# Counting node degrees by two 56-wide one-hots, and looking up three of sixteen tiles of the first layer on TensorE

### What is the reference?

```python
h = jnp.maximum(_layernorm(x, axis=-1), 0.0)
# first layer, d = 16
src, dst = edge_index
xs, xd = h[src], h[dst]
def reflection(a, b):
    t = relu(concatenate([a, b], axis=1) @ W1.T + b1)
    return t @ W2.T + b2
def householder(v):
    vn = v / maximum(norm(v, axis=1, keepdims=True), 1e-12)
    return eye(d)[None] - 2.0 * vn[:, :, None] * vn[:, None, :]
F_s, F_d = householder(reflection(xs, xd)), householder(reflection(xd, xs))
L_sd = -einsum('eki,ekj->eij', F_s, F_d)
deg = zeros(n).at[src].add(1).at[dst].add(1)
r = 1.0 / sqrt(maximum(deg, 1e-05))
coef = r[src] * r[dst]
msg_s = coef[:, None] * einsum('eij,ej->ei', L_sd, xd)
msg_d = coef[:, None] * einsum('eji,ej->ei', L_sd, xs)
out = relu(h - zeros_like(h).at[src].add(msg_s) - zeros_like(h).at[dst].add(msg_d))
x = x + out
...
```

### Which lines change?

The count splits a node number by 56 in place of 112, so that both one-hots are 56 wide, in steps of 32 tiles instead of 16. The count table (56 by 2 x 56) is copied to SBUF and brought back to the old layout (112 by 2 x 28) by two small products.

In the first layer POOL gathers 13 tiles of a chunk instead of 16. For the other three DVE compares the low digits with four ranges (`columns`), PE multiplies a table of 16 channels and the inverse root of the degree, split into two fp16 terms, with these one-hots (`pick0`, 8 products of 384 columns, between the second and the third group of a scatter), DVE keeps the wanted of seven high digits (`keep_high0`), PE folds the 119 rows to 17 channels for each tile (`fold0`, 3 small fp32 products, ahead of a scatter's wait), and ACT copies the rows into the gather's buffer ahead of the pack (`put_in0`). The digits are read back from DRAM by a DMA for each chunk.

```diff
-DC = 16
+DC = 32
 DI = 4
-DU = 10
+DU = 2
+Q = 56
 BT = 160
 BLOCKS = TILES // BT
 BP = BT // (2 * CT)
-PT = {1: 4, 2: 9, 3: 3}
+STEPS = TILES // DC
+assert STEPS % DU == 1
+PT = {0: 3, 1: 4, 2: 9, 3: 3}
...
+        unused = stat_h[:, :, 2:4, :, :].rearrange("p s a k t -> p s (a k t)")
+        L0 = B * PT[0] * EP
+        oht = {0: unused[0:NP, :, 0:L0].rearrange("p s (b e) -> p s b e", b=B),
+               1: part_of(hid16, 0, (2, B, PT[1] * EP))} | {
             n: part_of(dig_p.bitcast(F16), 0, (2, B, PT[n] * EP)) for n in (2, 3)}
-        lob = {1: part_of(packed16, 0, (2, 2, PT[1] * EP))} | {
+        lob = {0: unused[0:HR, :, L0:L0 + 2 * PT[0] * EP].rearrange("p s (q e) -> p s q e", q=2),
+               1: part_of(packed16, 0, (2, 2, PT[1] * EP))} | {
             n: part_of(dig_g.bitcast(F16), 0, (2, 2, PT[n] * EP)) for n in (2, 3)}
+        masked0 = part_b[:, :, :, :].rearrange("p q c t -> p (q c t)").bitcast(F32)[0:HR, 0:PT[0] * EP]
+        p_picked0 = p_pick[0:HR, 0:PT[0] * EP]
+        p_folded0 = p_pick[0:EP, PT[0] * EP:PT[0] * (EP + CR)]
...
-                gather_chunks(0, table0, (0,), lambda s, t, d: gat[:, s, t, 0:R0], CT)
+                gather_chunks(0, table0, (0,), lambda s, t, d: gat[:, s, t, 0:R0], CT - PT[0])
...
+                def put_in0(s, chunk):
+                    act.wait_ge(s_folded[0], chunk + 3)
+                    act.wait_ge(s_gfree[0], chunk + 1)
+                    nc.scalar.activation(gat[:, s, CT - PT[0]:CT, 0:CR],
+                                         p_folded0.rearrange("p (t c) -> p t c", c=CR),
+                                         ACT.Copy, scale=1.0 / SCALE16).then_inc(s_put_in[0], 1)
                 def pack(i, s):
-                    act.wait_ge(s_gat[0][s], (i + 1) * (CT * 16))
+                    put_in0(s, 2 * i + s)
+                    act.wait_ge(s_gat[0][s], (i + 1) * ((CT - PT[0]) * 16))
+                    act.wait_ge(s_put_in[0], 2 * i + s + 2)
...
+            def digit_onehots(s, step, at):
+                dve.wait_ge(s_cnt_mm, step + 1)
+                for d in range(2):
+                    for out, digit in zip(digits(s), (place, group)):
+                        last = v.tensor_tensor(out[:, d], digit[:, d, at].rearrange("p (o t) -> p o t", t=DI)
+                                               .unsqueeze(2).to_broadcast((EP, DC // DI, Q, DI)),
+                                               iota_kt[:, :, :].unsqueeze(1)
+                                               .to_broadcast((EP, DC // DI, Q, DI)), ALU.is_equal)
+                last.then_inc(s_cnt_oh, 1)
             dve.sem_inc(s_cnt_mm, 2)
-            with dve.Fori(0, TILES // DC // DU) as i:
+            with dve.Fori(0, STEPS // DU) as i:
                 for s in range(DU):
-                    dve.wait_ge(s_cnt_mm, DU * i + s + 1)
-                    a, b = digits(s % 2)
-                    at = bass.ds(i * (DU * DC) + s * DC, DC)
-                    for d in range(2):
-                        for out, digit, k in ((a, place, NP), (b, group, G)):
-                            last = v.tensor_tensor(out[:, d], digit[:, d, at].rearrange("p (o t) -> p o t", t=DI)
-                                                   .unsqueeze(2).to_broadcast((EP, DC // DI, k, DI)),
-                                                   iota_kt[:, 0:k, :].unsqueeze(1)
-                                                   .to_broadcast((EP, DC // DI, k, DI)), ALU.is_equal)
-                    last.then_inc(s_cnt_oh, 1)
+                    digit_onehots(s, DU * i + s, bass.ds(i * (DU * DC) + s * DC, DC))
+            digit_onehots(0, STEPS - 1, slice((STEPS - 1) * DC, STEPS * DC))
...
+            dve.wait_ge(s_node, node_step["counted"])
+            v.tensor_copy(accs[0:Q, 0:2 * Q], p_a[0:Q, 0:2 * Q]).then_inc(s_counted, 1)
             dve.wait_ge(s_node, node_step["degrees"])
-            c.link(v.tensor_copy(degs[:, :, :], p_a[0:NP, 0:2 * G].rearrange("p (d g) -> p d g", d=2)))
+            c.link(v.tensor_copy(degs[:, :, :], p_d[0:NP, 0:2 * G].rearrange("p (d g) -> p d g", d=2)))
...
                 step(v.tensor_tensor(m[:, :, :, :], m[:, :, :, :], mt[:, :, :, :], ALU.subtract), 13)
+                look_ahead()
...
+                def split_rows0():
+                    capped = stat[:, 0, :]
+                    c.link(v.tensor_scalar(capped, rows0[:, :, C], SCALE16, None, ALU.min))
+                    by_lo = rows0[:, :, 0:C].rearrange("p (h b) c -> p b h c", b=B)
+                    root_by_lo = capped.rearrange("p (h b) -> p b h", b=B)
+                    high, low = (tabs_r[:, :, q, :].rearrange("p b (h c) -> p b h c", c=CR) for q in range(2))
+                    for b in range(B):
+                        v.tensor_scalar(high[:, b, :, 0:C], by_lo[:, b], SCALE16, None, ALU.mult)
+                        last = v.tensor_copy(high[:, b, :, C], root_by_lo[:, b])
+                    c.link(last)
+                    for b in range(B):
+                        v.scalar_tensor_tensor(low[:, b, :, 0:C], by_lo[:, b], SCALE16, high[:, b, :, 0:C],
+                                               ALU.mult, ALU.subtract)
+                        last = v.tensor_tensor(low[:, b, :, C], root_by_lo[:, b], high[:, b, :, C], ALU.subtract)
+                    c.link(last)
+                def keep_high0(s, chunk):
+                    dve.wait_ge(s_picked[0], chunk + 3)
+                    dve.wait_ge(s_folded[0], chunk + 2)
+                    v.scalar_tensor_tensor(masked0, lob[0][:, s, 1, :], high_r[:, 0:1], p_picked0,
+                                           ALU.is_equal, ALU.mult).then_inc(s_masked[0], 1)
...
+                columns(0, 0, 0, 0, range(B))
+                columns(0, 0, 1, 1, range(B))
+                keep_high0(0, 0)
+                keep_high0(1, 1)
...
+                    if more:
+                        columns(0, i + 1, s, chunk + 2, range(B))
+                    messages0(c, s, chunk, packed[:, s, :, 0, :], packed[:, s, :, 1, :],
+                              rs[:, s, :].unsqueeze(2).to_broadcast((EP, CT, C)),
+                              rd[:, at].unsqueeze(2).to_broadcast((EP, CT, C)), wide[:, at, :],
+                              onehot_tile=lambda t: onehot_tile(0, chunk, s, t),
+                              look_ahead=lambda: keep_high0(s, chunk + 2) if more else None)
...
+            def count(s, step):
+                pe.wait_ge(s_cnt_oh, step + 1)
+                a, b = digits(s)
+                for d in range(2):
+                    for t in range(DC):
+                        last = te.matmul(p_a[0:Q, d * Q:(d + 1) * Q], a[:, d, t // DI, :, t % DI],
+                                         b[:, d, t // DI, :, t % DI], start=False, stop=False, skip_group_check=True)
+                last.then_inc(s_cnt_mm, 1)
+            with pe.Fori(0, STEPS // DU) as i:
                 for s in range(DU):
-                    pe.wait_ge(s_cnt_oh, DU * i + s + 1)
-                    a, b = digits(s % 2)
-                    for d in range(2):
-                        for t in range(DC):
-                            last = te.matmul(p_a[0:NP, d * G:(d + 1) * G], a[:, d, t // DI, :, t % DI],
-                                             b[:, d, t // DI, :, t % DI],
-                                             start=False, stop=False, skip_group_check=True)
-                    last.then_inc(s_cnt_mm, 1)
-            te.matmul(p_a[0:NP, 0:2 * G], zeros[0:1, 0:NP], zeros[0:1, 0:2 * G], start=False, stop=True,
+                    count(s, DU * i + s)
+            count(0, STEPS - 1)
+            te.matmul(p_a[0:Q, 0:2 * Q], zeros[0:1, 0:Q], zeros[0:1, 0:2 * Q], start=False, stop=True,
                       skip_group_check=True).then_inc(s_node, 1)
+            pe.wait_ge(s_const, 12)
+            pe.wait_ge(s_counted, 1)
+            by_half = accs[0:Q, 0:2 * Q].rearrange("p (d g r) -> p r d g", d=2, r=2)
+            for r, half in enumerate((identity[0:Q, 0:NP], shift[:, :])):
+                last = te.matmul(p_d[0:NP, 0:2 * G], half, by_half[:, r], start=r == 0, stop=r == 1)
+            last.then_inc(s_node, 1)
...
+            def pick0(s, chunk):
+                pe.wait_ge(s_oht[0], chunk + 1)
+                pe.wait_ge(s_masked[0], chunk + 1)
+                pe.wait_ge(s_put_in[0], chunk + 1)
+                for k in range(2 * B):
+                    last = te.matmul(p_picked0, tabs_r[:, k % B, k // B, :], oht[0][:, s, k % B, :],
+                                     start=k == 0, stop=k == 2 * B - 1)
+                last.then_inc(s_picked[0], 1)
+            def fold0(s, chunk):
+                pe.wait_ge(s_masked[0], chunk + 2)
+                for k in range(PT[0]):
+                    last = te.matmul(p_folded0[:, k * CR:(k + 1) * CR], masked0[:, k * EP:(k + 1) * EP],
+                                     fold_r[:, :], start=True, stop=True)
+                last.then_inc(s_folded[0], 1)
...
```

(153 more changed lines are left out.)

12 lines of the change are left out of this document (4 added, 8 removed).

### What does the profiler show before the change?

One profiled execution on the slowest core, in us unless ns is written; L12 is line 12 of the kernel. 1 busy time (PEld: TensorE's weight loads), 2 busy tenths in 40 slices (PEclk: granted clock), 3 DMA queues, 4 the chain that ended last, 5 costly groups with the idle time before them and its releaser, 6 DMA issues.

```text
span 3865.1 us, 51005 instructions
## 1 busy us (share of the span) xinstructions
PE 2873.6 (74%) x14338; PEld 2288.6 (59%) x14338; DVE 2726.1 (71%) x5687; ACT 982.6 (25%) x1768; POOL 2629.7 (68%) x2755
## 2 busy tenths in 40 slices
PE   6927888898888822888888886666627878788883
PEld 6915666666666612777777774433315667667662
DVE  7857777777777737988878775666524777777764
ACT  0002222222222201655655551000001111121110
POOL 0067777777777546777777774777743777777774
PEclk9997888788888856999989897888857989898896
DMA  3030111101111013111111112333301122212111
GB/s 103 0 97 8 8 21 8 21 8 21 8 8 21 6 24 97 20 20 20 20 20 18 20 15 43 79 78 75 76 18 28 29 44 30 43 32 44 42 30 23
DMA packets 153960, 128.25 MB, mean 33 GB/s; under 512 B 67713, under 2 KB 135947, under 8 KB 150722
## 3 DMA queue, kind: packets, MB, share of 16 engines
q1 hardware_dynamic: 72578, 99.91, 9.8%
q0 software_dynamic: 81344, 27.91, 7.9%
HBM read 97.62 MB, written 30.02 MB: 33 GB/s over the span
## 4 chain that ended last, share of the span: by engine, by line
POOL 49%; issue 23%; PE 9%; DMA 9%; DVE 8%; POOLq 1%; DVEq 1%; ACT 0%; ACTq 0%; SPq 0%
POOL gat L567 44%; DMA gat<-table,istage 6%; PE p_pair L1659 4%; POOL last_rows L619 2%; DMA gat<-table2f,istage 2%; POOL istage L558 2%; POOL starts L609 1%; PE p_pick L1937 1%; PE p_pair L1891 1%; DVE wide L1349 1%; DVE wide L1338 1%; DVE m L1548 1%; DVE stat_m L1301 1%; DVE stat_m L974 0%; DVE ab L1541 0%
## 5 line engine op out<-in xcount | busy, mean ns | idle before, releaser
L567 POOL DMA_INDIRECT gat<-table,istage x2050 | 2068.4, 1009 | 659.8 <-issue 566.1
L1633 PE MATMUL p_acc<-onehot,stat_m 128*112 128x448 bf16 x4000 | 1037.9, 427 | 178.7 <-DVEq L1398 133.6
L1633 PEld LDWEIGHTS p_acc<-onehot,stat_m 128*112 128x112 bf16 (+1 forms) x4000 | 948.2, 306 | 253.4 <-issue 173.5
L956 DVE TENSOR_SCALAR onehot<-iota_lo,lstage 128x448 bf16<-128x448 f16 x1200 | 416.0, 360 | 36.3 <-PE p_acc L1633 36.3
L567 POOL DMA_INDIRECT gat<-table2f,istage x350 | 346.6, 990 | 115.3 <-issue 94.0
L736 ACT ACTIVATE hid<-p_pair,b1c 128x512 f32<-128x512 f32 x200 | 137.6, 688 | 675.1 <-PE p_pair L1871 675.1
L1745 PE MATMUL p_pair<-stat_m,tabs 112*112 112x512 f16 x800 | 244.2, 467 | 45.3 <-DVE stat_m L1301 45.3
L1891 PE MATMUL p_pair<-w2t,hid 128*128 128x256 f32 x800 | 223.1, 429 | 1.8 <-DVEq L1547 1.8
L609 POOL DMA_INDIRECT starts<-rows,first_edge x56 | 58.6, 1046 | 239.0 <-DVEq L1272 207.4
L1312 DVE SCALAR_TENSOR_TENSOR prod<-onehot,row_high,p_pair 112x1024 f16<-112x1024 f16 x100 | 127.6, 1276 | 130.0 <-PE p_e L1759 74.9
L1937 PE MATMUL p_pick<-stat_m,tabs 112*112 112x384 f16 x400 | 108.8, 435 | 147.6 <-DVE stat_m L1301 147.6
(11 more groups left out here) (286 smaller groups left out, 4593.5 us busy)
## 6 DMA issues: line engine op xcount, KB each, us to landing
gat<-table,istage POOLq DMA_INDIRECT x2050, 2.4
onehot<-digits_t SPq DMA_DIRECT2D x50, 504.0 KB, 4.7
running<-wide SPq DMA_DIRECT2D x15, 1280.0 KB
stat_m<-starts SPq DMA_DIRECT2D x10, 1600.0 KB, 6.4
packed<-digits_t SPq DMA_DIRECT2D x50, 224.0 KB, 4.1
onehot<-digits_t SPq DMA_DIRECT2D x50, 168.0 KB, 4.1
starts<-wide SPq DMA_DIRECT2D x1, 8000.0 KB, 23.5
ea<-in_edge_attr_dram SPq DMA_DIRECT2D x50, 125.0 KB
```

Source lines behind the costliest of these rows:

```text
L567: pool.indirect_dma_start(row(s, t, d), None, table, bass.IndirectOffsetOnAxis(istage[:, s, d, t:t + 1], 0)).then_inc(s_gat[n][s], 16)
L956: row = v.tensor_scalar(onehot_row(4, g, 0, k), iota_lo[0:EP, :], lstage[:, s, 0, t:t + 1], None, ALU.is_equal)
L1633: last = te.matmul(acc, masks[:, s, q, :, g * og + k], onehot_row(ring, g, d, k), start=False, stop=False, skip_group_check=True)
```

### What were the times without the change?

| what | number |
|---|---|
| time, median of 3 runs | 3861.49 us |
| the profiled execution's own time / its span | 3866.81 us / 3865.1 us |
| PE busy in the span | 2873.6 us (74%) |
| DVE busy | 2726.1 us (71%) |
| POOL busy | 2629.7 us (68%) |
| ACT busy | 982.6 us (25%) |
| mean granted TensorE clock | 0.840 |
| gathers from the fp32 tables, L567, all layers but the third | x2050, 2068.4 us busy, 1009 ns each, 659.8 us idle before them |
| chain that ended last, by engine | POOL 49%, issue 23%, PE 9%, DMA 9%, DVE 8% |

### What was expected?

The prediction took TensorE, then VectorE, to bound the count, and a ring of TensorE, ScalarE and VectorE the first layer, not the gathers: 3861 - 60 - 6 + 68 + 9 = 3872 us; predicted 3870 us, between 3805 and 3915.

### Did it help?

Run time went up by 0.82%.

The changed kernel took 3891.01 us (median of four runs, 3888.6 to 3899.92) against 3860.12 us of the kernel before: a ratio of 1.0082, with a 95% interval of 1.0061 to 1.0103. It is slower by about 31 us. The profiled execution has a span of 3886.8 us, 21.7 us over that of before.

What follows compares the result with a forecast made beforehand.

Steps and rivals of the forecast that it cites:

- The count: Count stage: with 56 stationary columns VectorE sets the stage, 109 us plus about 8 us, taking some 60 us off.
- near 60 ns: Count's products on TensorE: the weight load pacing each product shrinks from about 104 ns to this with 56 columns.
- The gathers: First layer: GpSimd looks like the limit but is not; three gathers fewer a chunk give back perhaps 6 us.
- The pick: Inside first-layer scatter: eight products of 384 columns add about 1.35 us a chunk, 68 us over 50 chunks.
- that ring: First-layer loop, 21.3 us a chunk: TensorE waits for weighted masks, they for ScalarE's copy, it for the next chunk's network.
- VectorE's extra work: First layer: VectorE's added work for the lookup lies in its own wait of 3.1 us a chunk.
- The start of the layer: Start of the first layer: gains a load of digits, a pick and a fold, about 9 us.
- The rival: First-layer scatter: shorter pause keeps clock up, first products run twice as fast, near 3760 us; faster by over 0.2%: 0.38.

### Why was the prediction right about the side and short on the size?

The change made the kernel slower because the lookup costs more in the first layer (some 91 us) than the count gives (65 us with the count alone on the kernel before, 3800.25 us against 3865.37). The forecast was 3870 us, a little slower; the result was 3891.01 us. It saw why gathers could not pay and that the pick costs more than they give, and took the ends of the blocks of ten chunks for chunks like the others. There the changed kernel loses 34 us in four places, 22 of them by a new wait for a load on SyncE's queue. That wait alone decides between slower and no change: with the digits loaded one pair earlier the whole change took 3865.77 us against 3865.37 us. So the side was right in part by luck. The forecast took the loop to grow by 62 us (68 for the pick less 6 for the gathers), 1.24 us for each chunk alike, which is 53 us for the 43 intervals from chunk to chunk inside the blocks. These steady intervals grew by only 38 us, and the price that was too high stood in for the block ends that were left out. The kernel was slower through a wait that was not forecast.

- **The count, forecast to give 60 us: right.** The step was that a product is paced by its weight load, so that half the columns free TensorE and VectorE sets the stage. The trace after shows 61 products in 3.42 us, 56 ns each, where they took 104 ns, though each now streams 56 columns instead of 28; VectorE now works 108.3 us without a pause, where 109 us were forecast, and TensorE waits for it. The weight loads have rows of their own. In the kernel before:

```profile
L1659 PEld LDWEIGHTS p_pair<-onehot,stat_m 128*112 128x112 bf16 x1600 | 166.7, 201 | 26.8 <-DVE onehot L889 26.8
```

With the count alone, 0 to 300 us:

```profile
L1675 PE MATMUL p_pair<-onehot,stat_m 128*56 128x56 bf16 x1600 | 90.5, 229 | 37.1 <-DVE onehot L890 37.1
L1675 PEld LDWEIGHTS p_pair<-onehot,stat_m 128*56 128x56 bf16 x1600 | 87.4, 149 | 40.3 <-DVE onehot L890 40.3
```

So 1600 loads of 112 columns kept TensorE busy for 166.7 us, 104 ns each, as long as the products (166.8 us), and 1600 loads of 56 columns for 87.4 us, 55 ns each, beside 90.5 us of products: load and product shrank together, with half the columns loaded and twice the columns streamed. The "near 60 ns" of the forecast was the author's estimate, a little high.

- **The gathers, forecast to give only 6 us although GpSimd was never idle: right in kind, small in size.** With three gathers of each chunk left out of the kernel before, and nothing put in their place, it took 3849.56 us instead of 3865.37, 16 us less where 150 gathers of 1.25 us (from start to start in the trace before) would be 187 us. GpSimd then waited 192.4 us for buffers, and most steady chunks stayed at 20.5 us. The forecast missed that the first chunk's rows also land sooner, about 8 us. A full engine that heads the chain was here an engine that ran beside the limit at nearly the same pace. The limit was the ring in which TensorE's scatter and network, ScalarE's copy and VectorE's masks follow one another; that TensorE's scatter lies in it is shown by the next point, while the links through ScalarE and VectorE are read from the waits and were changed by no run.

- **The pick, forecast to add 1.35 us a chunk to that ring, 68 us: right in kind, too high.** Its eight products took 1.47 us in a steady chunk and put the second half of the scatter off by 1.31 us, so the price of the work itself was right. But the slow first half of the scatter was 0.26 us shorter on average (5.47 us against 5.73), and the steady chunk grew by 1.1 us, from the usual 20.5 to 21.6 us. With one product instead of eight the changed kernel took 3836.04 us, 55 us less, and the steady chunk was back at 20.5 us, though VectorE's compares and masks and the fold were all still there. These lay in waits, as forecast: in the changed kernel VectorE's wait for ScalarE's copy is 134.9 us in 44 chunks, 3.1 us each as before. (The row of the kernel before from which the 1.35 us were worked out has eight products in 1.50 us, but its edges cut two of them; from start to start a product of 448 columns took 0.209 us there, eight of them 1.67 us.)

- **VectorE's extra work, forecast to lie in its own wait of 3.1 us a chunk: the step that failed, at four block ends.** It holds in a steady chunk. After ten chunks VectorE runs a scan of 7.2 us, and the pick, which stands in the middle of a scatter, needs compares that come behind this scan. SyncE loads the digits for them only behind the store that waits for the scan, so VectorE waited for them 6.6 us on average (26.6 us in four times), and TensorE stood still for 11.0 us on average where it had run on before. The block ends grew from 25 to 27 us to 34 to 35 us, 34 us in all. With the digits of one more pair of chunks loaded ahead of the store they took 28 to 30 us and the kernel 25 us less. Even then they took 12 us more than before, and TensorE still stopped for 4.9 us on average at the pick, for compares that come behind the scan. The order of SyncE's queue is in the diff, in lines that the excerpt leaves out; the forecast had priced the lookup from a steady chunk alone.

- **The start of the layer, forecast at 9 us: it took 16.** Against the count alone, ScalarE's copy of the second chunk's rows starts at 265.0 us instead of 248.6: VectorE waits 4.4 us for the load of the digits, then pick, mask, fold and copy run one after the other for each of two chunks, and TensorE comes to them out of a wait of 92 us, at a granted clock of 0.50, so that a pick takes 2.78 us instead of 1.47.

- **The rival, that the fold shortens TensorE's pause and the clock stays up: it did not happen.** The idea was that the fold, put into TensorE's wait ahead of a scatter, would leave too little pause for the clock to fall; that a shorter pause keeps the clock up was the author's assumption, and no run shows it. That wait fell from 2.5 us to 1.2 us a chunk, but the first half of the scatter still ran slow. The windows of the changed kernel (length, busy us and instructions by engine, granted clock, DMA) show 0.68 in the first half, between two levels (0.50 until 1017 us, 1.00 after 1018), and 1.00 in the pick and the start of the second half:

```profile
1014.70:1019.40 4.70, 4.69 (x16) 4.26 (x17) 4.58 (x15) 0.00 (x0) 3.54 (x4) 0.68 0.07 7
1019.40:1020.90 1.50, 1.50 (x10) 1.25 (x9) 1.50 (x2) 0.00 (x0) 1.18 (x2) 1.00 0.05 7
...
953.00:956.00 3.00, 2.91 (x9) 2.22 (x10) 3.00 (x11) 0.00 (x0) 0.45 (x1) 0.50 0.06 5
```

The last line is the pick at a block's end, after TensorE had stood still: it runs at a granted clock of 0.50 and takes 2.81 us, where the pick of a steady chunk takes 1.47 us at 1.00.

By the starts of ScalarE's copies, one a chunk, the sum closes: the second chunk comes 47.6 us earlier (64.0 by the count, less 16.4 at the start of the layer), and the 48 intervals from there take 1096.2 us instead of 1022.2, 74.0 us more. Of these, 38 lie in the 43 steady intervals, 34 in the four block ends and 2 in the first interval. That leaves 26 us; the two medians differ by 31 us and the two spans by 22 us. The two edits of the changed kernel, each taken alone, shorten the 48 intervals by 51.3 us (one product in the pick, nearly all of it in steady chunks) and by 22.5 us (the earlier load, all of it at the block ends). The sum of the two is so near to 74.0 by chance: each changes almost only the steady chunks or the block ends, while 12 us at the block ends stay with the load moved, and with one product the steady chunks are 11 us shorter than before, since those of 21.5 to 23 us are gone as well.

### What carries over to other kernels?

Before work is moved off a busy engine, ask whether the loop would be shorter if that work were simply gone; an engine with no idle time may only keep pace with a ring of other engines, and the receiver of the work is then the one that counts. Price the added work at every kind of iteration, above all at those where something else (a scan, a store) comes in between, and follow each new wait back through the program order of the queue that serves it. A change of two parts can hide a good half: here the count alone was worth 65 us. And check a forecast term by term even where the side was right: here one term that was too high made up for one that was missing.

### What did the runs show of the hardware that was not expected?

Steady chunks of three different kernels kept nearly the same length of 20.5 us: the kernel before, the one without three gathers and the one with a pick of one product, although TensorE had 1.77 us a chunk more to do in the last (fold and one product, 1.44 + 0.33 us). In the changed kernel the intervals went round in threes, 21.0, 22.3 and 21.5 us, with scatters of about 9.6, 10.8 and 10.0 us in turn; only the slow stretch at the scatter's beginning differed (4.90 and 6.15 us for the same 16 products in two neighbouring chunks, against 3.53 us for the other 16). The same products on the same engine thus had two prices, by where in the chunk the granted clock rose; why it rose there was not tried.

The count's products in the changed kernel kept one pace at both levels of the clock. TensorE worked in bursts there, with short waits for VectorE, and the granted clock was 0.50 from 64 to 75 us and 1.00 from 99.8 to 103.2 us; from start to start the products took 53.7 ns in the first stretch and 53.5 ns in the second. So the lower clock cost this stream, whose pace went with the columns of the weight load (104 ns with 112, 56 ns with 56), nothing that these rows show, while the scatter's products of 448 columns took longer under it: 16 of them 4.90 us at a mean granted clock of 0.68, and 16 others 3.53 us, in rows that show 1.00.
